# A selective-scan mixer: three of four blocks prepared beside the scan, the convolution on TensorE, part of the gating on GpSimd

## What was changed

Blocks 1 to 3 are no longer prepared ahead of the scan: the preparation of block i + 1 is put between the items of block i (its convolution between those of block i - 1), through one free PSUM bank, with rotating tiles in place of tiles for all blocks. The convolution is folded into the input projection: four sets of weights, each scaled by one tap, with the even taps in one PSUM bank and the odd ones in another, which VectorE adds, shifted by one position. GpSimd makes the scaled weights during the first FFN. For blocks 0 to 2 GpSimd does the gating and its low half, and it makes the low half of xc for blocks 1 to 3; ScalarE makes the high half of xc and the absolute value in softplus. Loops of the hardware (Fori) become unrolled code, and the filler matmuls ahead of the scan are gone. Lines removed from the functions shown above are left out here.

```diff
-                m_raw = fb("m_raw", [P, 2 * T])
-                dt_b = m_raw[:, :].rearrange("p (m t) -> p m t", m=MC)
+                m_raw = fb("m_raw", [P, NM])
...
+                cwh, cwl = fb("cwh", [P, 4, MC * P], F32R), fb("cwl", [P, 4, MC * P], F32R)
...
-                xc = fb("xc", [P, MC, NT])
-                sz = fb("sz", [P, MC, NT])
-                dt = fb("dt", [P, MC, NT])
-                du = fb("du", [P, MC, NT])
+                xc = fb("xc", [P, 3, MC, T])
+                sz = fb("sz", [P, 3, MC, T])
+                dt = fb("dt", [P, 2, MC, T])
+                du = fb("du", [P, 2, MC, T])
                 g_hi = fb("g_hi", [P, MC, T], F32R)
...
+                xs_lo = fb("xs_lo", [P, MC, T], F32R)
                 m_y = fb("m_y", [P, MC, T])
...
+        def scan_items(item, beside, finish):
+            for i in range(NB):
+                for q in range(ITEMS):
+                    item(i, q)
+                    if i:
+                        finish(i - 1, q)
+                    beside(i, q)
+            for q in range(12):
+                finish(NB - 1, q)
         def mix_pe(pe, L):
+            def taps(i, m, bank, odd):
+                w = slice(m * P, (m + 1) * P)
+                for back, j in ((0, 2), (2, 0)) if odd else ((0, 3), (2, 1)):
+                    out = ps[:, bank, back:T]
+                    here = slice(i * T, (i + 1) * T - back)
+                    pe.matmul(out, cwh[:, j, w], xn_hi[:, here], start=(back == 0), stop=False, skip_group_check=True)
+                    pe.matmul(out, cwh[:, j, w], xn_lo[:, here], start=False, stop=False, skip_group_check=True)
+                    last = pe.matmul(out, cwl[:, j, w], xn_hi[:, here], start=False, stop=(back == 2), skip_group_check=True)
+                last.then_inc(M["x_odd" if odd else "x_even"], 1)
+            def z_proj(i, m, bank):
+                w = slice(M_IN + (MC + m) * P, M_IN + (MC + m + 1) * P)
+                mm3(pe, ps[:, bank, :], mh[:, w], ml[:, w], xn_hi[:, cut(i)], xn_lo[:, cut(i)], True, True).then_inc(M["zproj"], 1)
...
+            taps(0, 0, 0, False)
+            taps(0, 0, 1, True)
...
+            taps(0, 1, 2, False)
+            taps(0, 1, 3, True)
...
+            z_proj(0, 0, 5)
+            z_proj(0, 1, 4)
+            pe.wait_ge(*M("conv", 1))
+            taps(1, 0, 0, False)
+            taps(1, 0, 1, True)
+            bc_proj(0, 6)
             pe.wait_ge(*M("dt_w", 2))
+            pe.wait_ge(*L("normed", NB))
+            dt_proj(0, 7)
+            taps(1, 1, 2, False)
+            taps(1, 1, 3, True)
...
+            def ahead(i, q):
+                if i + 1 < NB:
+                    if q in (0, 2):
+                        if q == 0:
+                            pe.wait_ge(*M("conv", 2 * i + 4))
+                        else:
+                            pe.wait_ge(*M("sz_raw", 2 * i + 1))
+                        z_proj(i + 1, q // 2, FREE_BANK)
+                    if q == 13:
+                        pe.wait_ge(*M("sz_raw", 2 * i + 2))
+                        after(pe, "x_new", i)
+                        bc_proj(i + 1, FREE_BANK)
+                    if q == 16:
+                        pe.wait_ge(*M("bc_lo", i + 2))
+                        dt_proj(i + 1, FREE_BANK)
+                if i + 2 < NB:
+                    if q == 20:
+                        pe.wait_ge(*M("v", 2 * i + 4))
+                        pe.wait_ge(*L("xn_lo", i + 3))
+                        taps(i + 2, 0, FREE_BANK, False)
+                    if q == 22:
+                        pe.wait_ge(*M("xc_raw", 2 * i + 5))
+                        taps(i + 2, 0, FREE_BANK, True)
+                    if q == 25:
+                        pe.wait_ge(*M("conv", 2 * i + 5))
+                        taps(i + 2, 1, FREE_BANK, False)
+                    if q == 28:
+                        pe.wait_ge(*M("xc_raw", 2 * i + 6))
+                        taps(i + 2, 1, FREE_BANK, True)
...
+            def item(i, q):
...
+                spread_b(i, q + SPREAD_AHEAD)
+                if m == 0:
+                    spread_c(i, n + 1)
+                ahead(i, q)
...
+            def finish(i, q):
+                if q == 9:
...
+                    if i + 2 < NB:
+                        pe.wait_ge(*M("sz_raw", 2 * i + 4))
+                    elif i + 1 < NB:
+                        pe.wait_ge(*M("v", 2 * i + 4))
                     for m in range(MC):
                         pe.wait_ge(*M("g_lo", 2 * i + m + 1))
...
+                        last = mm3(pe, ps[:, FREE_BANK, :], mh[:, w], ml[:, w], g_hi[:, m, :], g_lo[:, m, :], m == 0, m == MC - 1)
                     last.then_inc(M["out"], 1)
...
+            def x_raw(i, m, bank):
+                act.wait_ge(*M("x_even", 2 * i + m + 1))
+                after(act, "ylin", 2 * (i - 2))
+                act.activation(xc[:, i % 3, m, :], ps[:, bank, :], ACT.Identity, bias=conv_bias(m)).then_inc(M["xc_raw"], 1)
+            def z_raw(i, m, bank):
+                act.wait_ge(*M("zproj", 2 * i + m + 1))
+                after(act, "gated", 2 * (i - 2))
+                act.activation(sz[:, i % 3, m, :], ps[:, bank, :], ACT.Identity).then_inc(M["sz_raw"], 1)
...
+            def x_high(i):
+                act.wait_ge(*M("xc", 2 * i + 2))
+                after(act, "dtproj", i)
+                act.activation(xs_hi[:, :, :], xc[:, i % 3, :, :], ACT.Identity).then_inc(M["xs_hi"], 1)
...
+            def softplus_abs(i):
+                act.wait_ge(*M("v", 2 * i + 2))
+                after(act, "db", 32 * (i - 1))
+                act.activation(du[:, i % 2, :, :], dt[:, i % 2, :, :], ACT.Abs).then_inc(M["vabs"], 1)
+            def softplus_exp(i):
+                act.wait_ge(*M("vabs", i + 1))
+                act.activation(du[:, i % 2, :, :], du[:, i % 2, :, :], ACT.Exp, scale=-1.0).then_inc(M["e"], 1)
+            def softplus_ln(i):
+                act.wait_ge(*M("e", i + 1))
+                act.activation(du[:, i % 2, :, :], du[:, i % 2, :, :], ACT.Ln, bias=1.0).then_inc(M["ln"], 1)
...
+            x_raw(0, 0, 0)
+            x_raw(0, 1, 2)
+            x_silu(0)
+            x_high(0)
+            for m in range(MC):
+                act.wait_ge(*M("zproj", m + 1))
+                act.activation(sz[:, 0, m, :], ps[:, 5 - m, :], ACT.Silu).then_inc(M["sz"], 1)
+            load_table(act, ACT.Exp)
+            one_high(act, L, LAST)
+            x_raw(1, 0, 0)
+            bc_high(0, 6)
+            step_raw(0, 7)
+            softplus_abs(0)
...
+            softplus_exp(0)
+            softplus_ln(0)
+            x_raw(1, 1, 2)
...
+            def ahead(i, q):
+                if i + 1 < NB:
+                    if q == 4:
+                        z_raw(i + 1, 0, FREE_BANK)
+                    if q == 7:
+                        z_raw(i + 1, 1, FREE_BANK)
+                    if q == 10:
+                        x_silu(i + 1)
+                        z_silu(i + 1)
+                    if q == 11:
+                        x_high(i + 1)
+                    if q == 17:
+                        bc_high(i + 1, FREE_BANK)
+                    if q == 21:
+                        step_raw(i + 1, FREE_BANK)
+                    if q == 22:
+                        softplus_abs(i + 1)
+                        softplus_exp(i + 1)
+                    if q == 23:
+                        softplus_ln(i + 1)
+                if i + 2 < NB:
+                    if q == 24:
+                        x_raw(i + 2, 0, FREE_BANK)
+                    if q == 29:
+                        x_raw(i + 2, 1, FREE_BANK)
+            def finish(i, q):
+                if q == 9:
                     after(act, "out", i)
                     for m in range(MC):
                         act.wait_ge(*M("gated", 2 * i + m + 1))
                         split_hi(act, g_hi[:, m, :], m_y[:, m, :]).then_inc(M["g_hi"], 1)
+            scan_items(item, ahead, finish)
...
+            def odd_taps(i, m, bank):
+                dve.wait_ge(*M("xc_raw", 2 * i + m + 1))
+                dve.wait_ge(*M("x_odd", 2 * i + m + 1))
+                dve.tensor_tensor(xc[:, i % 3, m, 1:T], ps[:, bank, 0:T - 1], xc[:, i % 3, m, 1:T], ALU.add).then_inc(M["conv"], 1)
...
+            odd_taps(0, 0, 1)
+            odd_taps(0, 1, 3)
+            one_normalise(dve, L, LAST)
+            dve.wait_ge(*M("xs_hi", 1))
+            for m in range(MC):
+                split_lo(dve, xs_lo[:, m, :], xc[:, 0, m, :], xs_hi[:, m, :]).then_inc(M["xs_lo"], 1)
+            odd_taps(1, 0, 1)
+            bc_low(0, 6)
...
             softplus_end(0)
+            odd_taps(1, 1, 3)
             dt_times_xc(0)
...
+            def item(i, q):
+                input_term(i, q + 1)
...
+            def ahead(i, q):
+                if i + 1 < NB:
+                    if q == 15:
+                        bc_low(i + 1, FREE_BANK)
+                    if q == 25:
+                        softplus_end(i + 1)
```

(214 more changed lines are left out.)

116 lines of the change are left out of this document (17 added, 99 removed).

## The computation

```python
xz = x @ in_proj_w.T                        # x: layernorm, (4, 512, 128); xz: 512 features
x_ssm, z = jnp.split(xz, 2, axis=-1)        # 256 channels each
xc = causal depthwise convolution of x_ssm with 4 taps + conv_b
xc = jax.nn.silu(xc)
xp = xc @ x_proj_w.T                        # 33 columns: dt_r, B (16), C (16)
dt = jax.nn.softplus(dt_r @ dt_proj_w.T + dt_proj_b)
dA = jnp.exp(dt[..., None] * A)             # A = -exp(A_log)
dBx = dt[..., None] * Bv[:, :, None, :] * xc[..., None]
def step(h, inps):                          # over the 512 positions, h: (4, 256, 16)
    dA_t, dBx_t, C_t = inps
    h = dA_t * h + dBx_t
    return h, jnp.einsum('bdn,bn->bd', h, C_t)
y = ys + xc * D
return y * jax.nn.silu(z) @ out_proj_w.T    # x = x + this
```

## Baseline

| | before |
|---|---|
| median of 3 runs | 1747.73 us |
| profiled execution | 1746.81 us, its span 1745.0 us |
| TensorE busy | 1618.9 us (93%) |
| VectorE busy | 1271.1 us (73%) |
| ScalarE busy | 1015.5 us (58%) |
| GpSimd busy | 992.1 us (57%) |
| VectorE scans (L946) | 128, mean 1208 ns |
| GpSimd products with C (L990) | 128, mean 1345 ns |

### One profiled run, no edit

The page is one execution under the profiler, slowest core; times in us unless marked ns, Lnnn a source line. Parts: engine busy times, 40 slices in busy tenths (PEclk is TensorE's granted clock), DMA queues, the critical chain, the costliest instruction groups (busy, mean ns, idle before and its releaser), DMA issues.

```text
span 1745.0 us, 24874 instructions
## 1 busy us (share of the span) xinstructions
PE 1618.9 (93%) x7176; PEld 1216.1 (70%) x7176; DVE 1271.1 (73%) x2156; ACT 1015.5 (58%) x2065; POOL 992.1 (57%) x955
## 2 busy tenths in 40 slices
PE   8999767877899999999899999998999999999998
PEld 6777523333467767777788777887887778878886
DVE  5555799999855766888587567885775678856666
ACT  4343655454444356676477666664776666656665
POOL 1101066766510038888434487894343888878887
PEclk9999989999999999999999999999999999999999
DMA  2000000000000036676200056662000656656764
GB/s 105 11 1 0 1 1 0 0 0 0 24 2 1 0 95 171 157 170 161 67 1 1 22 150 150 175 175 68 1 1 10 151 155 171 174 141 170 176 170 107
DMA packets 57680, 136.78 MB, mean 78 GB/s; under 512 B 10251, under 2 KB 33251, under 8 KB 57187
## 3 DMA queue, kind: packets, MB, share of 16 engines
q1 hardware_dynamic: 57571, 135.47, 30.3%
HBM read 133.33 MB, written 2.10 MB: 78 GB/s over the span
## 4 chain that ended last, share of the span: by engine, by line
PE 63%; DVE 4%; ACT 4%; issue 2%; POOL 2%; PEldq 1%; POOLq 0%; PEld 0%; ACTq 0%; DVEq 0%
PE ps L226 18%; PE ps L227 17%; PE ps L228 17%; PE ps L1496 2%; PE ps L1481 1%; PE ps L1482 1%; PE ps L1483 1%; PE ps L778 1%; POOL m_hc L990 1%; POOL e_lo L234 1%; PEldq L215 1%; PE ps L366 1%; PE ps L1484 0%; DVE p L1673 0%; PE ps L377 0%
## 5 line engine op out<-in xcount | busy, mean ns | idle before, releaser
L234 POOL TENSOR_TENSOR e_lo<-e_h,e_hi 128x512 fp32r<-128x512 f32 (+1 forms) x368 | 475.9, 1293 | 128.5 <-ACT e_hi L231 117.9
L1146 ACT ACTIVATE e_s<-ps 128x512 f32<-128x512 f32 (+1 forms) x368 | 220.1, 598 | 269.0 <-PE ps L228 268.3
L1302 DVE TENSOR_TENSOR ps<-e_s,ps 128x512 f32<-128x512 f32 x352 | 244.6, 695 | 181.2 <-PE ps L228 150.0
L226 PE MATMUL ps<-xn_hi,eh 128*128 128x512 f32 x704 | 285.2, 405 | 10.3 <-ACT e_s L1146 7.4
L227 PE MATMUL ps<-xn_lo,eh 128*128 128x512 f32 x704 | 279.8, 397 | 0.0
L228 PE MATMUL ps<-xn_hi,el 128*128 128x512 f32 x704 | 279.3, 397 | 0.0
L1307 DVE TENSOR_TENSOR e_h<-ps,rwb 128x512 f32<-128x512 f32 x352 | 243.2, 691 | 16.2 <-DVE ps L1302 4.8
L990 POOL TENSOR_TENSOR m_hc<-m_h,m_c 128x512 f32<-128x512 f32 x128 | 172.1, 1345 | 121.5 <-DVE m_h L946 118.4
L234 POOL TENSOR_TENSOR el<-e_raw,eh 128x128 fp32r<-128x128 f32 (+1 forms) x352 | 222.1, 631 | 23.6 <-ACT eh L1135 23.6
L231 ACT ACTIVATE e_hi<-e_h 128x512 fp32r<-128x512 f32 (+1 forms) x368 | 229.4, 623 | 7.5 <-DVE e_h L1307 7.3
L778 PE MATMUL ps<-m_hc,const 128*128 128x512 f32 x256 | 148.1, 661 | 50.2 <-POOL m_hc L990 45.4
(11 more groups left out here) (232 smaller groups left out, 3322.9 us busy)
## 6 DMA issues: line engine op xcount, KB each, us to landing
e_raw<-in_experts SPq DMA_DIRECT2D x176, 192.0 KB, 3.9
rwb<-rw_rows SPq DMA_DIRECT2D x64, 352.0 KB
rwb<-rw_rows SPq DMA_DIRECT2D x80, 256.0 KB
rwb<-rw_rows SPq DMA_DIRECT2D x32, 320.0 KB
rwb<-rw_rows SPq DMA_DIRECT2D x48, 192.0 KB
rwb<-rw_rows SPq DMA_DIRECT2D x32, 224.0 KB
rwb<-rw_rows SPq DMA_DIRECT2D x32, 160.0 KB
rwb<-rw_rows SPq DMA_DIRECT2D x80, 64.0 KB
```

The lines of the kernel that those rows point to most:

```text
L226: pe.matmul(out, w_hi, x_hi, start=start, stop=False, skip_group_check=True)
L234: return eng.tensor_tensor(lo, full, hi.bitcast(F32), ALU.subtract)
L1146: act.activation(e_s[0:rows_, buf, :], ps[0:rows_, 4, :], ACT.Silu).then_inc(S["silu"], 1)
L1302: dve.tensor_tensor(ps[:, bank, :], e_s[:, buf, :], ps[:, 5, :], ALU.mult).then_inc(S["gated"], 1)
```

## A guess before measuring

VectorE was taken to bound the scan stretch; before it, VectorE and ScalarE worked in turns. Preparation saves 34 us and the scan grows 7: 1747.7 - 34 + 7, about 1721 us, range 1709 to 1735.

## Measured

The edit hardly moved the run time (-0.2%).

| | before | after |
|---|---|---|
| median | 1748.77 us (14 runs) | 1745.15 us (14 runs, 1742.37 to 1748.26) |
| ratio to before | | 0.998, 95% interval 0.9972 to 0.9988 |
| span of the profiled execution | 1745.0 us | 1743.0 us |
| first scan, last update of x in the mixer ends | 221.35, 474.1 us | 190.71, 471.7 us |

The kernel is faster by 0.2%, 3.6 us by the medians, where about 27 us were forecast. The first scan comes 30.6 us sooner, and the last ends only 2.4 us sooner.

A forecast was written before the change was run, and what follows sets the result against it.

The forecast's parts named there:

- The shorter preparation: Mixer stretch before the first scan: only block 0's chain stays, about 27 us of 61.85, so 35 us go.
- VectorE's work in the scan: Mixer scan stretch: 128 items at 1.71 us are 219 us, and VectorE's other work falls from 26 to about 17 us.
- The waits in the scan: Mixer scan stretch: VectorE waits about 5 us per block at GpSimd's items 2 to 11, and 2 more for clumps.
- the 2 us per block for clumps: Mixer scan stretch: VectorE's waits for bunched work of TensorE and ScalarE, table loads included, 2 us per block.
- GpSimd as the larger of the two: Scan items 2 to 11: GpSimd's added work, some 8 us against 4 us of slack, costs VectorE about 5 us per block.
- The rival named for the other side: Scan blocks: waits on the one free bank and ScalarE's four table loads cost 12 us or more each; about 1752 us; slower 0.04.

## Afterwards

### Why the prediction was wrong

The direction was right; the size and the range were not: 1721 us (1709 to 1735) was forecast, 1745.15 us was measured. The main cause is in ScalarE's row beside the scan: with its 12 table loads left out (silu of three blocks and the logarithm replaced by absolute values) the kernel took 1725.91 us, 19.2 us less, and the stretch of the scan fell from 273.05 to 255.40 us.

By the two profiles the forecast missed the mixer's end by about 25 us: the preparation became 2.2 us shorter than summed, the scan stretch 21.3 us longer, and 5.6 us came from outside the mixer.

- **The shorter preparation: right.** Only block 0's chain would be left ahead of the scan, about 27 us of 61.85, so 35 us would go (34 in the sum). The stretch became 25.61 us, 36.2 us less.
- **VectorE's work in the scan: within 3 us, in part by luck.** 128 items at 1.71 us and 17 us of extras make 236 us; it was busy 238.54 us, 243.67 before. But the gating and low halves that left it had taken 11.9 us before (the two lines below: busy us, mean ns of one), not 7.6 us at 1.27 us per pair. And the 17 us are 26 less the 9 us that leave; the low halves of B and C and the odd taps that come, 4.7 us measured, are not in them. The two errors nearly cancel.

```profile
L966 DVE TENSOR_TENSOR m_y<-m_y,sz 128x512 f32<-128x512 f32 x6 | 6.0, 1034 | 0.0
L234 DVE TENSOR_TENSOR g_lo<-m_y,g_hi 128x512 fp32r<-128x512 f32 x6 | 5.9, 1029 | 0.0
```

- **The waits in the scan: the term that was mis-sized.** The forecast was 5 us per block at GpSimd's items and 2 for clumps of TensorE and ScalarE, 21 us in three blocks, and the stretch was given as about 252 us, though 236 and 21 are 257: 5 us of the miss are this slip. Measured are 34.5 us of waits (273.05 - 238.54). The step that failed is the 2 us per block for clumps: the table loads alone were worth 5.9 us per block (17.65 us in three). ScalarE looked half idle before (119.73 us busy of 244.77), but its exponential is only a few items ahead of the scan. At item 10 of block 0 it had 4.9 us from the end of one exponential to the moment when the scan wanted the next, and two loads of 1.28 us, four silus and the exponential took 5.5 us; at item 23 it had 3.1 us, and two loads, a copy, a pass of 1.06 us and the exponential took 4.9 us. What is late there is late for all: GpSimd needs the copy of C, TensorE needs GpSimd's product before it spreads the next B, and TensorE came back from such idle time at a granted clock of 0.50, with B rows of 1.42 us instead of 0.79.
- **GpSimd as the larger of the two: not shown.** It was to cost 5 of the 7 us per block. Putting the gating and its low halves of three blocks back on VectorE cut the waits in the scan from 34.5 to 28.2 us, 2 us per block, and made VectorE's work 13.0 us longer; the kernel took 1754.69 us, 9.5 us more, so the place on GpSimd was right in itself. With the table loads gone and two handovers moved by one item, 16.0 us of waits remained. Of these, 9.3 us were three waits at item 12, where a product of GpSimd that was late behind low halves and six output matmuls stood ahead of the next B row. How they divide between the two engines stays open.
- **The FFN: missing in the sum.** The forecast had nothing outside the mixer. GpSimd's operations on the tap weights ran beside VectorE's splits, which took 2.71 and 2.75 us instead of 0.69, TensorE idled 3.15 us and ran at clock 0.50 for 6 us, and the FFN ended 5.6 us later. With these operations moved into VectorE's gaps the last update of x in the FFN came at 159.23 us instead of 164.28, and the kernel took 1736.66 us, ratio 0.9938 to the kernel before.
- **The rival named for the other side** was in-order waits on the one free PSUM bank and ScalarE's table loads at 12 us or more per block, to end at 1752 us. The waits were 11.5 us per block (34.5 in three), so in size this was nearly the measured case, and "slower" had been given 4%. The table loads are shown. The bank is not: VectorE's wait for the odd taps, which TensorE makes once the bank is free, fell from 4.4 to 0.4 us when the loads went, and no run changed the bank alone.

The gains of 19.2 us (no loads) and 8.5 us (tap weights moved) were measured one at a time; no run had both.

On ScalarE's loads, "ScalarE: Activation LUTs" of the Trainium skill, section "What ACT_TABLE_LOAD costs", gives 1283 ns for the load and about 2.66 us with a drain. The trace agrees with the first figure (1.28 us) and not with the second: the copy of C ended at 238.13 us, the load ran from 238.14 to 239.42, and the logarithm began at 239.44 us.

On the stretched splits, "SBUF — State Buffer" of the Trainium skill, section "SBUF: two separate sides", says that VectorE and GpSimd share a port pair as an exclusive lock: a VectorE operation with two SBUF inputs and a GpSimd operation that reads SBUF block each other, and the one that starts first holds the pair for its whole instruction. The trace agrees: a split of 0.69 us that began at 66.27 us, during a GpSimd operation of 2.53 us (65.90 to 68.43), took 2.71 us and ended 0.55 us after it, and alone it took 0.69 us again.

### What to carry to other kernels

When work is put beside a bounded stream, an engine's free time counts less than its lead. Read from the trace how long after the end of one of its items the stream wants the next one, and compare that with the longest stretch placed between the two, table loads included: here 4.9 us against 5.5, and 3.1 against 4.9. ScalarE was half idle before, and the loads still cost 17.65 us of the scan. The number of buffers alone doesn't give the lead, since the engine's other work in order (here the copy of C) can hold it back first. Functions that need no switch of the table are worth looking for before work is spread over the blocks; no correct kernel of that kind was run here. An operation on GpSimd in an "idle" stretch is not free while VectorE works on operands that all lie in SBUF: beside GpSimd's a split of VectorE went from 0.69 to 2.75 us and a cast from 0.43 to 1.69 us. Moving three operations of GpSimd, from 65.9 us to 81.2, 83.6 and 114.7 us, gave 8.5 us by the medians.

### What was not expected of the hardware

- TensorE's clock turned short waits into longer ones: after 3.15 us of idle it ran at 0.50 (1.2 of 2.4 GHz) from 68 to 74 us. In the scan the same went with TensorE's waits of only 0.34 to 1.11 us for GpSimd's products and the copy of C (210 to 216 us): the granted clock was 0.93 from 213 to 215 us and 0.50 from 215 to 221 us.
- A table load between two operations of ScalarE cost its 1.28 us and no more, and absolute values stood between exponentials without any load (1.06 us for 128x1024).
